# Normalisation in four groups, with the variance summed by ACT, in a twelve-layer decoder kernel

## The chip, the cores and the metric

The kernel runs on one core of a Trainium2 chip. The metric is the device time of one execution in microseconds (us), lower is better. A NeuronCore has a matrix engine (TensorE, PE in the rows; its weight loads are PEld), a vector engine (VectorE, DVE), an activation engine (ScalarE, ACT), GpSimd (POOL) and SyncE (SP), which here issues the transfers. Each runs its own instruction list; they meet through semaphores.

## The reference, cut to what matters

Twelve layers each take a normalised copy of the residual stream `x` (16 batch elements, 128 tokens, 128 features, float32) and add their result to it. The part that the change touches is the normalisation:

```python
def _layernorm(x, axis=-1, eps=1e-05):
    m = jnp.mean(x, axis=axis, keepdims=True)
    v = jnp.var(x, axis=axis, keepdims=True)
    return (x - m) / jnp.sqrt(v + eps)

x = x + _L0_attn_ref(_layernorm(x, axis=-1), ...)     # and eleven more of this form

def _rmsnorm(x, g):                                   # twice inside the third layer
    return x * g * jax.lax.rsqrt(jnp.mean(x * x, axis=-1, keepdims=True) + EPS)
```

The tenth layer has two more layernorms inside it. That makes 14 layernorms and 2 rmsnorms.

## The kernel before, in words

Tokens lie on the 128 partitions. `x` is one SBUF tile of 128 x 16 x 128: 16 batch elements beside each other, each 128 features wide, so a sum over features is a sum along the free dimension. All 16 normalisations call one function, `layernorm`, which takes `x` and leaves two things: `xn`, the normalised values, and `xT`, the same turned so that features lie on partitions, as the next matmuls want it. Each call is a stage of its own: it has its own tiles and semaphores, and at its end all engines meet at a barrier before the next stage begins. Nothing of the next stage runs beside it. Some calls also hand SP a list of weight transfers (`loads`, `prefetch`).

Inside a call the order is written out by hand, with the batch in two halves of 8 elements (1024 columns each):

1. DVE sums each half over features (L260), turns the sums into means (L263) and subtracts them (L266, writes `xn`).
2. ACT squares each half (L283, writes `ln_square`).
3. DVE sums the squares of each half (L269) and turns the sum into a variance plus `eps` (L270).
4. ACT takes the square root (L286). `ACT_TABLE_LOAD` stands in front of the first one where another function's table was in use before.
5. DVE takes the reciprocal (L274) and multiplies, four batch elements at a time (L277).
6. PE turns these four through a matmul with the identity (L297).
7. ACT copies the four from PSUM to `xT`, with a scale and bias per feature where the layer has them (L289).

With `rms=True` step 1 is left out and the squares are of `x` itself.

Of the kernel before, what the change touches and what calls it, by code (L numbers as in the profile page):

```python
# [18 lines left out]
ALU = mybir.AluOpType  # L19
ACT = mybir.ActivationFunctionType  # L20
# [4 lines left out]
AX = mybir.AxisListType  # L25

P = 128
B = 16
T = 128
D = 128  # L30
# [3 lines left out]
GROUP = 4  # L34
GROUPS = B // GROUP
# [81 lines left out]
def wait(eng, sem, value, alone=None):  # L117

    if isinstance(value, int):
        if value > 0:
            eng.wait_ge(sem, value)
        return
    eng.wait_ge(sem, value)
    if alone is not None:
        eng.sem_inc(alone, 1)
# [94 lines left out]
def bcast(ap, axis, n):  # L222

    ap = ap.unsqueeze(axis)
    shape = list(ap.shape)
    shape[axis] = n
    return ap.broadcast_to(shape)
# [4 lines left out]
def layernorm(nc, K, x, xn, xT, scale=None, bias=None, eps=LN_EPS, rms=False, loads=(), prefetch=None):  # L232

    HALVES = (slice(0, B // 2), slice(B // 2, B))
    with Stage(nc) as s:
        sq = s.sb("ln_square", [P, B, D])
        mean, var = s.sb("ln_mean", [P, B]), s.sb("ln_var", [P, B])  # L240
        pt = s.ps("ln_transposed", [P, 4, GROUP, T])
        chain = s.sem("ln_chain")
        centred, squared, summed, std_ready = (s.sem(n) for n in ("ln_centred", "ln_squared", "ln_summed", "ln_std"))
        normed, transposed, loaded = s.sem("ln_normed"), s.sem("ln_transposed_s"), s.sem("ln_weights_loaded")
        src = x if rms else xn
        with s.block() as block:
            @block.sync
            def _(sp):
                for tile, source in loads:
                    sp.dma_start(tile, source).then_inc(loaded, 16)  # L250
                if prefetch is not None:
                    prefetch(sp)
                wait(sp, loaded, 16 * len(loads))

            @block.vector
            def _(dve):
                c = Chain(dve, chain)
                if not rms:
                    for h in HALVES:
                        c.count(dve.tensor_reduce(mean[:, h], x[:, h], AX.X, ALU.add))  # L260
                    for k, h in enumerate(HALVES):
                        c.until(1)
                        c.count(dve.tensor_scalar(mean[:, h], mean[:, h], 1.0 / D, None, ALU.mult))  # L263
                    for k, h in enumerate(HALVES):
                        c.until(1 - k)
                        dve.tensor_tensor(xn[:, h], x[:, h], bcast(mean[:, h], 2, D), ALU.subtract).then_inc(centred, 1)  # L266
                for k, h in enumerate(HALVES):
                    dve.wait_ge(squared, k + 1)
                    c.link(dve.tensor_reduce(var[:, h], sq[:, h], AX.X, ALU.add))  # L269
                    dve.tensor_scalar(var[:, h], var[:, h], 1.0 / D, eps, ALU.mult, ALU.add).then_inc(summed, 1)  # L270
                wait(dve, centred, 0 if rms else 2)
                for k, h in enumerate(HALVES):
                    dve.wait_ge(std_ready, k + 1)
                    c.link(dve.reciprocal(mean[:, h], var[:, h]))  # L274
                    for g in (2 * k, 2 * k + 1):
                        part = slice(GROUP * g, GROUP * g + GROUP)
                        dve.tensor_tensor(xn[:, part], src[:, part], bcast(mean[:, part], 2, D), ALU.mult).then_inc(normed, 1)  # L277

            @block.scalar
            def _(act):  # L280
                for k, h in enumerate(HALVES):
                    wait(act, centred, 0 if rms else k + 1)
                    act.activation(sq[:, h], src[:, h], ACT.Square).then_inc(squared, 1)  # L283
                for k, h in enumerate(HALVES):
                    act.wait_ge(summed, k + 1)
                    act.activation(var[:, h], var[:, h], ACT.Sqrt).then_inc(std_ready, 1)  # L286
                for g in range(GROUPS):
                    act.wait_ge(transposed, g + 1)
                    act.activation(xT[:, GROUP * g:GROUP * g + GROUP], pt[:, g], ACT.Identity,  # L289
                                   bias=bias if bias is not None else 0.0, scale=scale if scale is not None else 1.0)  # L290

            @block.tensor
            def _(pe):
                for g in range(GROUPS):
                    pe.wait_ge(normed, g + 1)
                    for j in range(GROUP):
                        last = pe.transpose(pt[:, g, j], xn[:, GROUP * g + j], K["ident"])  # L297
                    last.then_inc(transposed, 1)
# [839 lines left out]
def l0_attn(nc, K, w, X, XN, XT):  # L1138
    with Stage(nc) as s:
        wqkv, wp, bp = s.sb("w_qkv", [D, 3 * D]), s.sb("w_proj", [D, D]), s.sb("b_proj", [P, D])  # L1140
        layernorm(nc, K, X, XN, XT, loads=[(wqkv[:], w["L0_attn_w_qkv"]), (wp[:], w["L0_attn_w_proj"]), (bp[:], row(w["L0_attn_b_proj"]).broadcast_to([P, D]))])
        dense_attention(nc, K, "l0a", D, 8, XT, wqkv[:, 0:D], wqkv[:, D:2 * D], wqkv[:, 2 * D:], wp[:], X, X, bo=bp[:])


def l1_attn(nc, K, w, X, XN, XT):
    with Stage(nc) as s:
        wqkv, wp, bp = s.sb("w_qkv", [D, 3 * D]), s.sb("w_out", [D, D]), s.sb("b_out", [P, D])
        layernorm(nc, K, X, XN, XT, loads=[(wqkv[:], w["L1_attn_Wqkv"]), (wp[:], w["L1_attn_Wout"]), (bp[:], row(w["L1_attn_bout"]).broadcast_to([P, D]))])
        dense_attention(nc, K, "l1a", D, 8, XT, wqkv[:, 0:D], wqkv[:, D:2 * D], wqkv[:, 2 * D:], wp[:], X, X, bo=bp[:],
                  rope=True, causal=True)  # L1150


def l0_xattn(nc, K, w, X, XN, XT):


    layernorm(nc, K, X, XN, XT)
    sc = float(D) ** -0.5
    with Stage(nc) as s:
# [2146 lines left out]
```

## Time and profile before

| what | us |
|---|---|
| median of 3 runs | 3257.93 (3252.84 to 3259.51) |
| the profiled execution | 3261.06 |
| its span in the profile | 3259.3 |

The span is what the profile covers; the execution's own time is 1.76 us longer. In the rows, L12 is line 12 of the kernel, an idle time in brackets is that of the engine before the instruction with what ended it, and a row with a count (x2) covers that many instructions from the first one's start to the last one's end. `PEq` is PE's sequencer, which is how the barrier between two stages appears.

### The profile page before, as it was taken

To read this page: it belongs to the slowest core of one execution; us is meant where nothing else is said; L and a number is where in the kernel's file an instruction comes from. 1 tells how busy PE (TensorE), PEld (TensorE's weight loads), DVE (VectorE), ACT (ScalarE), POOL (GpSimd) and SP (SyncE) were. 2 spreads that over 40 slices of the span, in tenths; PEclk is the share of its full clock that TensorE was granted. 3 is DMA by queue.
4 is the path that set the end of the run, shared out by engine and by line. 5 is a ranking of instruction groups with operands and counts; after the bars stand their busy time and mean duration, and the time that the engine had idled before them with its cause. 6 is when DMAs were issued, how large, how long until landed. Compare 5 with 4: busy or idle time off the path is not lost. (4 is left out here: it accounts for less than half of the span.)

```text
span 3259.3 us, 39079 instructions
## 1 busy us (share of the span) xinstructions
PE 2052.4 (63%) x12111; PEld 1551.3 (48%) x12111; DVE 2068.3 (63%) x6030; ACT 802.5 (25%) x1393; POOL 860.3 (26%) x726
## 2 busy tenths in 40 slices
PE   5858899686797648999672455555493325000698
PEld 3534488345685327989612344444361114000587
DVE  4744554344555995565524999999417993886454
ACT  3433432233233412111122111111124113011232
POOL 2213233331232731111102121212012862012233
PEclk9958989797898878898775555555595557555699
DMA  1000000000000000000000000000100001000101
GB/s 56 1 2 1 11 16 15 5 1 5 16 20 11 0 0 1 1 1 1 0 1 3 1 1 1 1 1 1 53 1 2 0 7 6 2 0 3 21 21 28
DMA packets 41986, 25.71 MB, mean 8 GB/s; under 512 B 13192, under 2 KB 40139, under 8 KB 41675
## 3 DMA queue, kind: packets, MB, share of 16 engines
q1 hardware_dynamic: 40560, 22.84, 3.1%
q8 instruction: 90, 1.47, 0.2%
q14 instruction: 93, 0.76, 0.1%
q10 hardware_dynamic: 1243, 0.63, 0.1%
HBM read 21.15 MB, written 1.05 MB: 7 GB/s over the span
## 5 line engine op out<-in xcount | busy, mean ns | idle before, releaser
L1628 POOL TENSOR_TENSOR x_residual<-x_residual,gated 128x512 f32<-128x512 f32 x112 | 147.4, 1316 | 346.3 <-DVE gated L1566 314.8
L1488 PEld LDWEIGHTS p_out<-w_out,hidden 128*128 128x128 f32 x1792 | 216.7, 192 | 11.7 <-issue 4.1
L1488 PE MATMUL p_out<-w_out,hidden 128*128 128x128 f32 x1792 | 217.4, 275 | 0.0
L963 DVE TENSOR_REDUCE row_max<-p_scores 128x8 f32<-128x1024 f32 x96 | 113.1, 1220 | 156.7 <-PE p_scores L889 156.7
L2497 PE MATMUL p_expanded<-context,path 77*128 77x128 f32 x32 | 7.2, 425 | 272.9 <-PEq L181 272.9
L1590 DVE SCALAR_TENSOR_TENSOR hidden<-p_mul,b_mul,activated 128x512 f32<-128x512 f32 x144 | 106.5, 750 | 94.4 <-ACT activated L1546 69.1
L634 DVE MATCH_REPLACE8 unsorted_rest<-sorted,unsorted_rest 128x77 f32<-128x77 f32 x768 | 160.5, 228 | 0.0
L1009 ACT ACTIVATE probs_transposed<-p_scoresT 128x512 f32<-128x512 f32 x192 | 110.3, 602 | 199.1 <-PE p_scoresT L897 199.1
L297 PE MATMUL ln_transposed<-constants,x_normed 128*128 128x128 f32 x224 | 51.0, 421 | 160.2 <-DVE x_normed L277 160.2
L627 DVE MAX8 sorted<-unsorted_rest 128x8 f32<-128x77 f32 x1024 | 149.3, 228 | 0.0
L1546 ACT ACTIVATE activated<-p_in,b_in 128x512 f32<-128x512 f32 x144 | 97.2, 687 | 179.9 <-PE p_in L201 168.9
L396 POOL TENSOR_TENSOR probs<-probs,row_max 128x616 f32<-128x616 f32 x32 | 38.9, 1217 | 386.8 <-DVE threshold L651 386.8
L509 PE MATMUL p_misc<-constants,mixed_o 128*128 128x128 f32 x16 | 7.6, 476 | 211.0 <-DVE mixed_o L661 211.0
L1566 DVE TENSOR_TENSOR gated<-p_out,gates 128x512 f32<-128x512 f32 x104 | 72.1, 693 | 103.2 <-PE p_out L1488 103.2
L2497 PEld LDWEIGHTS p_expanded<-context,path 77*128 77x128 f32 x32 | 6.9, 332 | 273.1 <-issue 273.1
L897 PE MATMUL p_scoresT<-constants,shifted_scores 128*128 128x128 f32 x768 | 121.5, 294 | 19.9 <-DVE shifted_scores L971 19.9
L2634 DVE SCALAR_TENSOR_TENSOR part_dve<-v_padded,fir_long,part_dve 128x1024 f32<-128x1024 f32 x64 | 132.6, 2150 | 0.0
L297 PEld LDWEIGHTS ln_transposed<-constants,x_normed 128*128 128x128 f32 x224 | 45.6, 225 | 163.5 <-DVE x_normed L277 163.5
L503 PEld LDWEIGHTS p_misc<-v_and_ones,probs_transposed 77*128 77x128 f32 x512 | 114.2, 332 | 13.8 <-issue 13.6
L503 PE MATMUL p_misc<-v_and_ones,probs_transposed 77*128 77x9 f32 x512 | 111.8, 353 | 9.1 <-DVE x_normed L666 9.1
L897 PEld LDWEIGHTS p_scoresT<-constants,shifted_scores 128*128 128x128 f32 x768 | 87.8, 147 | 61.2 <-DVE shifted_scores L971 31.2
L2931 PE MATMUL p_y<-y_inverse_turned,a_times_x 128*128 128x128 f32 x640 | 116.5, 278 | 0.0
(555 smaller groups left out, 5832.9 us busy)
## 6 DMA issues: line engine op xcount, KB each, us to landing
constants<-in_constants SPq DMA_DIRECT2D x1, 2407.0 KB
w_in_and_mul<-in_L_ffn_w SPq DMA_DIRECT2D x16, 128.0 KB, 2.2
w_in_and_mul<-in_L_ffn_W SPq DMA_DIRECT2D x16, 128.0 KB, 2.2
w_in<-in_L_ffn_w SPq DMA_DIRECT2D x8, 256.0 KB, 5.2
w_out<-in_L_ffn_w SPq DMA_DIRECT2D x8, 256.0 KB, 5.7
w_in_and_mul<-in_L_ffn_rw SPq DMA_DIRECT2D x16, 128.0 KB, 2.2
w_out<-in_L_ffn_w SPq DMA_DIRECT2D x8, 128.0 KB, 2.2
w_out<-in_L_ffn_Wo SPq DMA_DIRECT2D x8, 128.0 KB, 2.2
```

What stands on the lines that cost most here:

```text
L503: last = pe.matmul(p_o[:, hh * (hd + 1):(hh + 1) * (hd + 1)], prT[:, q, h], va[:, j, hh], start=True, stop=True)
L627: last = dve.max(ranked[:, hf, h, 8 * r:8 * r + 8], (work[:, hf, h] if r else pr[:, j, hf, h]))
L634: last = dve.match_replace(work[:, hf, h], ranked[:, hf, h, 8 * r:8 * r + 8], (work[:, hf, h] if r else pr[:, j, hf, h]), NEG)
L897: last = pe.transpose(p_t[:, r % 2, h], pr[:, n % 2, GROUP * r + h], K["ident"])
L963: dve.tensor_reduce(top[:, n % 2, 8 * half:8 * half + 8], p_s[:, 2 * half:2 * half + 2].rearrange("p r h k -> p (r h) k"), AX.X, ALU.max). ...
L1009: act.activation(prT[:, r], p_t[:, r % 2], ACT.Exp, scale=sc).then_inc(S["exped"], 1)
L1488: last = pe.matmul(py[:, u % 2, t], hid[:, u % 2, c, t * P:(t + 1) * P], wo[:, e % 2, c], start=c == 0, stop=c == NC - 1)
L1546: act.activation(acted[:, c % 2], p1[:, c % 2], func, bias=bias).then_inc(S["act_done"], 1)
L1590: ins = dve.scalar_tensor_tensor(hid[:, u % 2, c], p2[:, c % 2], b2[:, e % 2, c:c + 1], acted[:, c % 2], ALU.add, ALU.mult)
L1628: pool.tensor_tensor(part, part, gated[:, u % 2], ALU.add).then_inc(S["added"], 1)
L2634: ins = dve.scalar_tensor_tensor(part_dve[:, b], src, tap, part_dve[:, b], ALU.mult, ALU.add)
L2931: last = pe.matmul(py[:, j, h], t1[:, j, h], yv[:, m, j, h], start=True, stop=True)
```

## The change

The call works in four groups of four batch elements. ACT's Square takes the negative mean as its bias, works on one batch element at a time (16 instructions of 128 columns) and gives the sum of its squares as a second output (`accum_out`); the square root divides by 128 and adds `eps` through its scale and bias. DVE no longer subtracts, squares' sums are no longer its work, and it applies mean and inverse in one operation per batch element. POOL writes `eps` into a one-column tile, and ACT begins with a square root of that tile whose result is not used.

```diff
-    HALVES = (slice(0, B // 2), slice(B // 2, B))
...
+            @block.gpsimd
+            def _(pool):
+                pool.memset(small[:], eps).then_inc(eps_ready, 1)
...
             @block.vector
             def _(dve):
-                c = Chain(dve, chain)
+                def add_up(g):
+                    dve.tensor_reduce(minus_mean[:, group(g)], x[:, group(g)], AX.X, ALU.add).then_inc(summed, 1)
+
+                def finish_mean(g):
+                    dve.wait_ge(summed, g + 1)
+                    dve.tensor_scalar(minus_mean[:, group(g)], minus_mean[:, group(g)], -1.0 / D, None, ALU.mult).then_inc(mean_ready, 1)
+
                 if not rms:
-                    for h in HALVES:
-                        c.count(dve.tensor_reduce(mean[:, h], x[:, h], AX.X, ALU.add))
-                    for k, h in enumerate(HALVES):
-                        c.until(1)
-                        c.count(dve.tensor_scalar(mean[:, h], mean[:, h], 1.0 / D, None, ALU.mult))
-                    for k, h in enumerate(HALVES):
-                        c.until(1 - k)
-                        dve.tensor_tensor(xn[:, h], x[:, h], bcast(mean[:, h], 2, D), ALU.subtract).then_inc(centred, 1)
-                for k, h in enumerate(HALVES):
-                    dve.wait_ge(squared, k + 1)
-                    c.link(dve.tensor_reduce(var[:, h], sq[:, h], AX.X, ALU.add))
-                    dve.tensor_scalar(var[:, h], var[:, h], 1.0 / D, eps, ALU.mult, ALU.add).then_inc(summed, 1)
-                wait(dve, centred, 0 if rms else 2)
-                for k, h in enumerate(HALVES):
-                    dve.wait_ge(std_ready, k + 1)
-                    c.link(dve.reciprocal(mean[:, h], var[:, h]))
-                    for g in (2 * k, 2 * k + 1):
-                        part = slice(GROUP * g, GROUP * g + GROUP)
-                        dve.tensor_tensor(xn[:, part], src[:, part], bcast(mean[:, part], 2, D), ALU.mult).then_inc(normed, 1)
+                    add_up(0)
+                    for g in range(1, GROUPS):
+                        add_up(g)
+                        finish_mean(g - 1)
+                    finish_mean(GROUPS - 1)
+                    dve.wait_ge(mean_ready, GROUPS)
+                for g in range(GROUPS):
+                    dve.wait_ge(std_ready, g + 1)
+                    dve.reciprocal(inv[:, group(g)], std[:, group(g)]).then_inc(inverted, 1)
+                    dve.wait_ge(inverted, g + 1)
+                    for b in range(GROUP * g, GROUP * g + GROUP):
+                        if rms:
+                            last = dve.tensor_scalar(xn[:, b], x[:, b], inv[:, b:b + 1], None, ALU.mult)
+                        else:
+                            last = dve.tensor_scalar(xn[:, b], x[:, b], minus_mean[:, b:b + 1], inv[:, b:b + 1], ALU.add, ALU.mult)
+                    last.then_inc(normed, 1)
 
             @block.scalar
             def _(act):
-                for k, h in enumerate(HALVES):
-                    wait(act, centred, 0 if rms else k + 1)
-                    act.activation(sq[:, h], src[:, h], ACT.Square).then_inc(squared, 1)
-                for k, h in enumerate(HALVES):
-                    act.wait_ge(summed, k + 1)
-                    act.activation(var[:, h], var[:, h], ACT.Sqrt).then_inc(std_ready, 1)
+                act.wait_ge(eps_ready, 1)
+                act.activation(unused[:], small[:], ACT.Sqrt)
+                for g in range(GROUPS):
+                    wait(act, mean_ready, 0 if rms else g + 1)
+                    for b in range(GROUP * g, GROUP * g + GROUP):
+                        last = act.activation(sq[:, b], x[:, b], ACT.Square, bias=0.0 if rms else minus_mean[:, b:b + 1],
+                                              accum_out=var[:, b:b + 1])
+                    last.then_inc(squared, 1)
+                    act.wait_ge(squared, g + 1)
+                    act.activation(std[:, group(g)], var[:, group(g)], ACT.Sqrt, bias=small[:], scale=1.0 / D).then_inc(std_ready, 1)
                 for g in range(GROUPS):
                     act.wait_ge(transposed, g + 1)
```

The copies to `xT` and PE's list stay as they were, `GROUP` is 4 and `GROUPS` is 4.

## Rows read from the trace of the kernel before

**Rows 1.** Busy line of the page, whole span: engine, us, share, instructions
```profile
...
PE 2052.4 (63%) x12111; PEld 1551.3 (48%) x12111; DVE 2068.3 (63%) x6030; ACT 802.5 (25%) x1393; POOL 860.3 (26%) x726
...
```

**Rows 2.** Timeline of the first call: start us, us, engine, line, operation [idle before]
```profile
...
19.12 2.35 DVE L260 TENSOR_REDUCE ln_mean<-x_residual 128x8 f32<-128x1024 f32 x2 [3.15 <-PEq L181]
...
21.39 0.29 DVE L263 TENSOR_SCALAR ln_mean<-ln_mean 128x8 f32<-128x8 f32 x2
...
22.84 2.19 ACT L283 ACTIVATE ln_square<-x_normed 128x1024 f32<-128x1024 f32 x2 [4.44 <-DVE x_normed L266]
...
25.05 1.28 ACT L286 ACT_TABLE_LOAD   x1
...
25.26 1.21 DVE L269 TENSOR_REDUCE ln_var<-ln_square 128x8 f32<-128x1024 f32 x1
26.35 0.21 ACT L286 ACTIVATE ln_var<-ln_var 128x8 f32<-128x8 f32 x1
...
26.66 0.20 DVE L274 RECIPROCAL ln_mean<-ln_var 128x8 f32<-128x8 f32 x1
...
26.90 1.29 DVE L277 TENSOR_TENSOR x_normed<-x_normed,ln_mean 128x512 f32<-128x512 f32 x2
...
27.64 3.68 PE L297 MATMUL ln_transposed<-constants,x_normed 128*128 128x128 f32 x16 [9.70 <-DVE x_normed L277]
...
28.80 0.60 ACT L289 ACTIVATE x_transposed<-ln_transposed 128x512 f32<-128x512 f32 x1 [1.87 <-PE ln_transposed L297]
...
31.36 0.60 ACT L289 ACTIVATE x_transposed<-ln_transposed 128x512 f32<-128x512 f32 x1 [0.26 <-PE ln_transposed L297]
...
32.68 2.05 PE L870 MATMUL p_shared<-x_transposed,w_qkv 128*128 128x512 f32 x2 [1.36 <-PEq L181]
...
```

**Rows 3.** Groups of instructions by shape, DVE: count | busy us, mean ns
```profile
...
L269 DVE TENSOR_REDUCE ln_var<-ln_square 128x8 f32<-128x1024 f32 x32 | 38.9, 1216 | 8.5 <-ACT ln_square L283 8.5
...
L2013 DVE TENSOR_SCALAR ctx_weighted<-context_transposed,w_cq_c_q 128x1232 f32<-128x1232 f32 x1 | 0.9, 914 | 0.0
...
L192 DVE TENSOR_SCALAR weights_cut_off<-w_in_and_mul 128x256 int32<-128x256 int32 x2 | 0.6, 284 | 0.0
...
```

**Rows 4.** Timeline of the first call without a mean: first and last on ACT
```profile
...
209.44 2.00 ACT L283 ACTIVATE ln_square<-x_normed 128x1024 f32<-128x1024 f32 x2 [0.71 <-PEq L181]
...
217.02 1.28 ACT L289 ACTIVATE x_transposed<-ln_transposed,g 128x512 f32<-128x512 f32 x2 [0.17 <-PE ln_transposed L297]
...
```

**Rows 5.** Timeline of the second call without a mean, the same of ACT
```profile
...
402.14 2.00 ACT L283 ACTIVATE ln_square<-latent_residual 128x1024 f32<-128x1024 f32 x2 [1.76 <-PEq L181]
...
404.16 1.28 ACT L286 ACT_TABLE_LOAD   x1
...
410.57 0.69 ACT L289 ACTIVATE x_transposed<-ln_transposed,g 128x512 f32<-128x512 f32 x1 [0.17 <-PE ln_transposed L297]
...
```

**Rows 6.** Groups of instructions by shape, ACT: count | busy us, mean ns
```profile
...
L286 ACT ACT_TABLE_LOAD x11 | 14.1, 1283 | 0.2
...
L286 ACT ACTIVATE ln_var<-ln_var 128x8 f32<-128x8 f32 x32 | 6.7, 208 | 9.7 <-DVE ln_var L270 9.5
...
L283 ACT ACTIVATE ln_square<-latent_residual 128x1024 f32<-128x1024 f32 x2 | 2.0, 1048 | 1.8 <-PEq L181 1.8
...
L2712 ACT ACTIVATE squares<-q 128x2048 f32<-128x2048 f32 x1 | 1.9, 1910 | 0.8 <-PEq L181 0.8
...
L1330 ACT ACTIVATE probs<-probs 128x128 f32<-128x128 f32 x3 | 0.9, 310 | 1.7 <-DVE probs L1337 1.7
...
```

**Rows 7.** Timeline of ACT alone at one of the scans
```profile
...
2496.37 3.90 ACT L2158 ACTIVATE decay<-delta,a 128x2048 f32<-128x2048 f32 x2
```

**Rows 8.** Timeline of POOL alone at the program's start
```profile
...
0.24 0.10 POOL L3298 MEMSET const-float32-0.0<- 128x1 f32 x1 [0.24 <-issue]
...
```

**Rows 9.** Windows around another call's end: us, busy (count) by engine, PEclk
```profile
...
849.20:853.60 4.40, 3.29 (x16) 3.05 (x16) 2.04 (x5) 2.28 (x4) 0.00 (x0) 0.68 0.05 6
853.60:855.60 2.00, 1.64 (x15) 1.67 (x15) 1.64 (x3) 1.14 (x2) 1.13 (x1) 0.96 0.00 0
...
```

More of the change, by code:

```diff
@@ L232, in layernorm, with group @@
 def layernorm(nc, K, x, xn, xT, scale=None, bias=None, eps=LN_EPS, rms=False, loads=(), prefetch=None):
-    HALVES = (slice(0, B // 2), slice(B // 2, B))
     with Stage(nc) as s:
         sq = s.sb("ln_square", [P, B, D])
-        mean, var = s.sb("ln_mean", [P, B]), s.sb("ln_var", [P, B])
+        minus_mean, var, std, inv = (s.sb(n, [P, B]) for n in ("ln_minus_mean", "ln_var", "ln_std", "ln_inverse"))
+        small, unused = s.sb("ln_eps", [P, 1]), s.sb("ln_unused", [P, 1])
         pt = s.ps("ln_transposed", [P, 4, GROUP, T])
[L242 to L245, printed above, removed]
+        eps_ready, summed, mean_ready, squared, std_ready, inverted, normed, transposed, loaded = (s.sem("ln_" + n) for n in (
+            "eps_ready", "summed", "mean_ready", "squared", "std_ready", "inverted", "normed", "transposed_s", "weights_loaded"))
+        def group(g):
+            return slice(GROUP * g, GROUP * g + GROUP)
         with s.block() as block:
@@ L287, in _ @@
                 for g in range(GROUPS):
                     act.wait_ge(transposed, g + 1)
-                    act.activation(xT[:, GROUP * g:GROUP * g + GROUP], pt[:, g], ACT.Identity,
+                    act.activation(xT[:, group(g)], pt[:, g], ACT.Identity,
                                    bias=bias if bias is not None else 0.0, scale=scale if scale is not None else 1.0)
```

## The prediction

> **What bounds the kernel now.** I read the page first, then the timeline of one call, then the groups of instructions for prices. The page says that no engine is full: PE and DVE are each busy for 63% of the span, ACT for 25% [rows 1]. So the kernel is bound by chains inside its stages, and shares of busy time don't price this change. The reader is to see the chain of a normalisation in its timeline [rows 2]. It begins with DVE's first reduction at 19.12 us and ends with ACT's last copy at 31.36 + 0.60 = 31.96: 12.84 us. PE's first matmul of the next stage starts at 32.68, 0.72 later, released by the barrier, and it reads what the copies wrote. So the call lies open on the path from end to end, and what it loses or gains the kernel does.
>
> Inside, DVE carries nearly all of it: reduction, mean, subtraction, the two reductions of squares, then reciprocal and multiply. ACT waits 4.44 us for its first Square. The table load (25.05 to 26.33) sits beside DVE's second reduction of squares (25.26 to 26.47), and the reciprocal starts at 26.66 behind that reduction in DVE's order. The load is hidden.
>
> L269 ran 32 times [rows 3], two per call, so there are 16 calls; 14 have a mean. The two without one begin with the Squares: the first takes 209.44 to 218.30, 8.86 us [rows 4]; the second 402.14 to 410.57 + 0.69, 9.12 us [rows 5]. All 16 make 14 x 12.84 + 8.86 + 9.12 = 198 us, 6% of the span. That is what can move.
>
> **The change, part by part.** I lay out the new call from its start (0) to the end of its last copy.
>
> *Start of a call with a mean.* DVE's two reductions of 1024 columns take 2.35 us, one of that size alone 1.216 [rows 2, 3]: neighbours overlap by 0.08. A 512-column operation takes 0.69 (two multiplies in 1.29, overlap added). Two reductions of 512 thus end at 1.29, the first mean (0.17, out of 0.29 for two) at 1.38, and ACT sees it some 0.04 later, as the multiply at 26.90 follows the reciprocal's end at 26.86 through a semaphore. Beside it ACT loads its table, 1.283 us where it must (11 of 16 calls [rows 6]), then takes the unused root, 0.21: ready at 1.4. POOL's memset of one column, 0.10 [rows 8], is hidden beside the load. I take 1.45 for the first Square. The later means come every 0.75 us or so, ahead of ACT; DVE's subtraction and its reductions of squares are gone.
>
> *Squares.* Without a per-partition operand ACT takes 310 ns for 128 columns and 1910 for 2048 [rows 6]: 0.833 ns a column. Two of 1024 take 2.00 where one alone takes 1.048 [rows 4, 6], so neighbours overlap by 0.10. With a per-partition operand two of 2048 take 3.90 [rows 7], 2.00 each with that overlap; less 1920 columns that is 0.40 for 128. From start to start: 0.30 with the mean as bias, 0.21 without. So the 16 Squares cost 4.8 us without their sums, against 2.19 for two large ones.
>
> *The summed output* has no row here. Call what it adds per Square r. Below: nothing, if the sum leaves with the Square. If it is a small instruction of its own, its nearest row is ACT's smallest, 128x8 in 208 ns [rows 6]: overlapping on both sides it adds 0.11, waiting for the Square's last column but overlapping the next one 0.21, and overlapping neither side 0.31. I take 0.19: a sum can't be read before its last column, which puts it near 0.21, but no semaphore stands between. Ends kept: 0 and 0.31.
>
> *Roots.* Each group's root waits for its own Square (0.10 of lost overlap and 0.04 of hand-over) and takes 0.208 + 0.09 for its bias column, 0.20 from start to start. A group is 4 x (0.30 + r) + 0.34 = 1.54 + 4r. DVE's part per group (below, 1.36) is shorter, PE's 16 transposes took 3.68 [rows 2], 0.92 a group: ACT sets the pace.
>
> *Tail behind the last root.* Reciprocal to multiply takes 0.24 (26.66 to 26.90 [rows 2]), 0.04 ahead of it. DVE's operation on 256 columns took 284 ns without per-partition scalars, one on 1232 columns with two of them 914 [rows 3]; at half of DVE's 1.03 ns a column (1.216 for 1024, 0.69 for 512) the 976 columns between are 508 and two scalars 122. For 128 columns with two: 284 - 66 + 122 = 340, from start to start 0.26; four take 1.12. From a multiply's end (26.90 + 0.69) to the copy (28.80) were 1.21, the copy is 0.60. ACT's copies of the first three groups (1.8 us) fit into the 2.6 us before the last. Tail: 3.21.
>
> *Sum.* With a mean: 1.45 + 6.16 + 16r + 0.10 + 3.21 = 10.92 + 16r, against 12.84: -1.92 + 16r. Without a mean, first call: start 0.3 (memset, hand-over, unused root), four groups of 4 x (0.21 + r) + 0.34, one scalar less in the tail but 0.69 for the copy (3.06): 8.18 + 16r against 8.86. Second: the load now stands in front of the first Square, uncovered, +1.09: 9.27 + 16r against 9.12. All together 14 x (-1.92) - 0.68 + 0.15 + 256r = -27.4 + 256r. It breaks even at r = 0.107. With r = 0.19: +21 us. On the profiled execution's 3261.06 that is 3282; the runs' median lies 3.1 lower, so I say 3279.
>
> The rows say that the load is followed at once by its instruction: it ends at 26.33, the root starts at 26.35 [rows 2]. The Trainium skill (ScalarE: Activation LUTs, What ACT_TABLE_LOAD costs) adds a drain of about 1.38 us to each load; by it the first Square would start at 2.83 in ten calls and 1.38 later in one, +15 in the sum. The trace doesn't agree, and I leave it out.
>
> The rows price a 128-column ACT instruction at 0.21 from start to start because neighbours overlap. The Trainium skill (VectorE: DVE Perf Modes, The TRN2 errata) speaks against cutting one tile into many: it gives ScalarE 224 cycles and one per column at 1.2 GHz, an estimate of 0.293 each, and asks for 512 columns or more. By it the 32 Squares without a bias would cost 2.7 us more in the sum.
>
> **The rivals.**
>
> *The sum comes free with the Square* (the other side). For it: DVE's long chain really goes, and nothing in the rows shows a second instruction. Against it: no row shows it free either. At r = 0 each call with a mean is 1.9 us shorter: -27, 3231. It decides from r below 0.08 (faster by over 0.2%).
>
> *The sum overlaps on both sides* (r near 0.11): +1, 3259. ACT's extra instructions then eat what DVE gave up, and nothing shows.
>
> *PE's clock.* Around another call's end the granted clock was 0.68, and 0.96, nearly 2.4 GHz, in the next two microseconds, with 1.64 us of matmul in them [rows 9], behind sixteen transposes without a break. In groups 2.3 us apart PE works 0.92 of each; if the clock then stays at 1.2 GHz, such a start takes some 1.6 us longer. At every call that would be 26 us on top; the rows show it for one, and a call whose clock doesn't rise there has nothing to lose. With it, or with r above 0.25: 3295 to 3310.
>
> *The unused root doesn't do what it says.* It brings the load forward, but the load was hidden before, so it gains nothing with a mean and costs 1.09 in one call. That is in the sum.
>
> **How the numbers follow.** A measurement tells about 0.2% from no change, 6.5 us, or r within 0.025 of break-even. Forecast, r from 0.135 to 0.25 (3265 to 3295): 0.59. Overlap on both sides, within 0.2%: 0.13. Free or nearly: 0.18. Slower still: 0.10. The forecast's own range is 3265 to 3295. The whole range takes 3247 to 3302 (r from 0.07 to 0.28): it leaves out most of the free case and the far end of the slow one. Faster 0.18, same 0.13, slower 0.69.
>
> **What the changed profile would show.** ACT's instructions per call: whether a second kind stands behind each Square, and how far one Square starts from the next (0.49 with a mean). The first Square 1.45 us after DVE's first reduction; a group every 2.3 us; the last root near 10.8, the last copy's end near 13.96. A copy to `xT` of group 0 only behind the last root. The load first in the second call without a mean, with the Squares behind it. I am wrong if Squares start 0.30 apart, if DVE's four operations take over 2.3 us and set the pace, or if time moves outside these calls.

## The result, and the profile after

| | median us | runs | span of the profiled execution |
|---|---|---|---|
| before | 3258.51 (3252.84 to 3259.51) | 4 | 3259.3 |
| after | 3276.80 (3274.07 to 3276.98) | 4 | 3275.2 |

The ratio is 1.0058, 95% interval 1.004 to 1.0075: slower by some 18 us, where 3279 was forecast. The number came out, the sum behind it did not. The calls were to be 21 us longer and are 7 us shorter; 22.6 us went to work that the change doesn't touch.

The page's busy line (it answers to [rows 1]): ScalarE has 73 us more, VectorE 36 less.

```profile
PE 2078.4 (63%) x12111; PEld 1555.9 (48%) x12111; DVE 2032.4 (62%) x6218; ACT 875.3 (27%) x1921; POOL 856.0 (26%) x742
```

The first call after, as a timeline (it answers to [rows 2]); left out are most of the Squares and their reads, which repeat the first three pairs:

```profile
19.25 1.28 ACT L291 ACT_TABLE_LOAD   x1 [0.68 <-PEq L181]
19.29 1.28 DVE L264 TENSOR_REDUCE ln_minus_mean<-x_residual 128x4 f32<-128x512 f32 x2 [3.14 <-PEq L181]
...
20.68 0.40 ACT L295 ACTIVATE ln_square<-x_residual,ln_minus_mean 128x128 f32<-128x128 f32 x1
20.99 0.19 ACT L295 ACTIVATION_READ_ACCUMULATOR ln_square<-x_residual,ln_minus_mean 128x1 f32 x1
21.08 0.39 ACT L295 ACTIVATE ln_square<-x_residual,ln_minus_mean 128x128 f32<-128x128 f32 x1
...
21.37 0.18 ACT L295 ACTIVATION_READ_ACCUMULATOR ln_square<-x_residual,ln_minus_mean 128x1 f32 x1
21.46 0.39 ACT L295 ACTIVATE ln_square<-x_residual,ln_minus_mean 128x128 f32<-128x128 f32 x1
...
22.36 0.30 ACT L299 ACTIVATE ln_std<-ln_var,ln_eps 128x4 f32<-128x4 f32 x1
...
22.77 0.18 DVE L279 RECIPROCAL ln_inverse<-ln_std 128x4 f32<-128x4 f32 x1 [0.67 <-ACT ln_std L299]
...
22.98 1.12 DVE L285 TENSOR_SCALAR x_normed<-x_residual,ln_minus_mean,ln_inverse 128x128 f32<-128x128 f32 x4
...
24.15 1.12 PE L310 MATMUL ln_transposed<-constants,x_normed 128*128 128x128 f32 x4 [6.03 <-DVE x_normed L285]
24.23 0.30 ACT L299 ACTIVATE ln_std<-ln_var,ln_eps 128x4 f32<-128x4 f32 x1
...
25.94 1.11 PE L310 MATMUL ln_transposed<-constants,x_normed 128*128 128x128 f32 x4 [0.67 <-DVE x_normed L285]
...
27.96 0.30 ACT L299 ACTIVATE ln_std<-ln_var,ln_eps 128x4 f32<-128x4 f32 x1
28.17 1.55 ACT L302 ACTIVATE x_transposed<-ln_transposed 128x512 f32<-128x512 f32 x3
...
30.83 0.60 ACT L302 ACTIVATE x_transposed<-ln_transposed 128x512 f32<-128x512 f32 x1 [1.11 <-PE ln_transposed L310]
```

A second instruction does stand behind each Square. It starts at 20.99, 0.09 before the Square ends (20.68 + 0.40 = 21.08), and the next Square starts at 21.08, 0.10 before the read ends: it overlaps on both sides. From Square to Square it is 0.38 to 0.40, from root to root 1.87. By ScalarE's groups (count, busy us, mean ns, idle us before; they answer to [rows 6]):

```profile
L295 ACT ACTIVATE ln_square<-x_residual,ln_minus_mean 128x128 f32<-128x128 f32 x192 | 74.0, 386 | 3.3 <-DVE ln_minus_mean L268 3.3
...
L295 ACT ACTIVATION_READ_ACCUMULATOR ln_square<-x_residual,ln_minus_mean 128x1 f32 x192 | 35.8, 186 | 0.0
```

The call runs from 19.25 to 31.43, 12.18 us against 12.84. TensorE's sixteen transposes, one row of 3.68 us in [rows 2], are four groups with pauses of 0.7 us. In the second call without a mean the load stands in front (ACT's timeline; it answers to [rows 5]):

```profile
404.33 1.28 ACT L291 ACT_TABLE_LOAD   x1 [1.75 <-PEq L181]
405.62 0.20 ACT L291 ACTIVATE ln_unused<-ln_eps 128x1 f32<-128x1 f32 x1
405.73 0.29 ACT L295 ACTIVATE ln_square<-latent_residual 128x128 f32<-128x128 f32 x1
```

That call has 10.51 us against 9.12, the other one without a mean 9.21 against 8.86.

To see where the time went, both timelines were cut into the 16 calls (from the first operation of VectorE or ScalarE to the end of the last copy) and the stages behind them. The table holds differences in us from the profiled execution of before, for after and for the experiments. "5th" is the stage behind the fifth call; the sparse attention is the 10th, the alignment path the 15th. A line's terms, with the 0.1 or 0.2 us ahead of the first call, make the difference of the spans.

| kernel | 16 calls | 4th | 5th | 6th | 7th | 10th | 15th | other ten | span |
|---|---|---|---|---|---|---|---|---|---|
| after | -6.9 | +3.5 | +1.7 | -2.5 | +4.4 | +7.7 | +4.1 | +3.6 | +15.9 |
| before_again | +0.5 | +2.2 | -0.1 | -2.9 | -0.1 | -0.7 | +0.1 | -3.5 | -4.4 |
| before_moved | +0.5 | +1.3 | +0.2 | -4.1 | -0.1 | +7.4 | +4.4 | +5.0 | +14.8 |
| before_moved_dve | +0.3 | +2.3 | 0.0 | -2.3 | -0.2 | +7.5 | +3.7 | -1.7 | +9.5 |
| before_dve_46 | +0.2 | +2.2 | 0.0 | +0.1 | 0.0 | -0.1 | -0.4 | +0.7 | +2.7 |
| after_dve_20 | -6.9 | +3.6 | +2.1 | -2.9 | +4.4 | -0.3 | +0.6 | +4.8 | +5.3 |
| after_filled | -10.0 | +4.2 | +1.8 | -1.8 | +4.6 | +8.4 | +2.6 | +4.1 | +13.7 |
| after_bunched | +33.9 | +0.4 | +0.1 | -2.7 | +2.2 | +7.2 | +2.9 | -3.3 | +40.7 |
| after_warm | -13.3 | +2.5 | +2.1 | -5.3 | +1.6 | +0.1 | -1.1 | +2.7 | -10.9 |
| shared_40 | -21.7 | +3.1 | +0.2 | -2.5 | +2.2 | -0.1 | -0.3 | +7.2 | -11.8 |
| shared_warm | -22.7 | +1.9 | +1.1 | -4.5 | +0.1 | -0.1 | +0.3 | -2.9 | -27.0 |
| before_warm | -5.5 | +1.0 | +0.9 | -1.2 | +3.0 | -0.4 | +0.3 | -1.9 | -4.0 |

The two largest places are VectorE's and neither is in a normalisation. In the sparse attention VectorE stops behind two of sixteen MAX8 (each writes 8 values out of 77 per partition) that don't depend on each other. VectorE's timeline at one trip of the loop, before:

```profile
1915.06 2.33 DVE L627 MAX8 sorted<-probs 128x8 f32<-128x77 f32 x16
```

and after:

```profile
1920.16 0.37 DVE L640 MAX8 sorted<-probs 128x8 f32<-128x77 f32 x2
1921.81 2.06 DVE L640 MAX8 sorted<-probs 128x8 f32<-128x77 f32 x14 [1.28 <-issue]
```

"issue" says that no semaphore, no buffer and no transfer of data was waited for. The theory that I set out to test: the change makes the engines' instruction lists longer (12 more on VectorE in a call with a mean, 10 in one without, so 116 at the tenth call's end; 33 more on ScalarE with the reads), loops that stand further back stand elsewhere in the list, and the engine waits for its instructions there (the **list theory**). For the 4th to 7th stage, where TensorE's busy time grew, a second: the transposes in groups with pauses cost the stages behind them their clock (the **clock theory**). The rivals: scatter between executions, and the forecast's own, a sum that costs 0.19 us per Square.

### The profile page after: what moved, and what is told of

Its sections match the earlier page's. It is cut to its first block and busy times, and to the rows that moved or that the text cites. A ratio compares the mean times of both kernels' runs of the same rounds, so it can differ in the third digit from the quotient of the medians.

```text
span 3275.2 us, 39811 instructions
## 1 busy us (share of the span) xinstructions
PE 2078.4 (63%) x12111; PEld 1555.9 (48%) x12111; DVE 2032.4 (62%) x6218; ACT 875.3 (27%) x1921; POOL 856.0 (26%) x742
## 5 line engine op out<-in xcount | busy, mean ns | idle before, releaser
L310 PE MATMUL ln_transposed<-constants,x_normed 128*128 128x128 f32 x224 | 62.4, 434 | 142.3 <-DVE x_normed L285 134.9
L516 PE MATMUL p_misc<-v_and_ones,probs_transposed 77*128 77x9 f32 x512 | 111.8, 353 | 15.9 <-DVE x_normed L679 15.9
```

The costliest lines, as they stand in the source:

```text
L516: last = pe.matmul(p_o[:, hh * (hd + 1):(hh + 1) * (hd + 1)], prT[:, q, h], va[:, j, hh], start=True, stop=True)
```

## The experiments

**1. How far do stages move by themselves?** before_again is the kernel before, unchanged.

> The kernel before, unchanged, once more: how far the stages move between two executions of one program. In the trace of after, the 16 calls together are 7.1 us shorter than before and the work between them 22.8 us longer; +7.7 lie in the sparse attention behind the tenth call, +4.1 in the alignment path behind the fifteenth, +3.5 and +4.4 behind the fourth and the seventh, and -2.5 behind the sixth. If these are scatter between executions, some of them show here as well, 2 us or more in a stage. If they belong to the changed program, every stage stays within 1 us of the first trace and the sum within 4 us.

One run took 3256.7 us. The 6th stage moved by -2.9, the 4th by +2.2, the first (among the other ten) by -3.8; the sparse attention and the alignment path stayed. So "every stage within 1 us" fell for three stages, which can't be charged to the change below some 4 us. For the rest this is one more execution only, and some of the kernels below move single stages further: the 9th by -7.7 in after_bunched (the same 2938 matmuls take 6.5 us less), the 11th by +3.0 in before_moved (its 675 matmuls take 2.7 us more). So what is said of a stage below rests on several kernels that agree.

**2. The lists alone.** Idle instructions in the kernel before, where the engine waits anyway: GpSimd in a block of its own, VectorE behind its last multiply, ScalarE ahead of the Squares (without a mean, behind them):

```diff
+            @block.gpsimd
+            def _(pool):
+                pool.engine_nop()
...
+                for _ in range(10 if rms else 12):
+                    dve.engine_nop()
...
+                    for _ in range(33 if here else 0):
+                        act.sem_inc(pad, 1)
```

> The kernel before with instructions that do nothing, put into each call where the engine waits anyway: 12 on VectorE (10 without a mean), 33 on ScalarE, GpSimd's place in the block. They make each engine's list exactly as long at every later stage as the change does; no operation of a normalisation is changed. The list theory (loops that stand elsewhere in the engines' lists stall at their ends) expects the sparse attention behind the tenth call +7 us, with VectorE's pause of some 1.3 us in each trip of its loop, the alignment path behind the fifteenth +4, the calls themselves within 0.3 us each, in all 1.003 to 1.005. The clock theory alone (the stages lose because TensorE's transposes come in groups) expects 0.999 to 1.002 and no change in those two stages.

3277.9 us, ratio 1.0055 (1.0038 to 1.0072): as slow as the change, with no operation of a normalisation changed and calls within 0.5 us each. The sparse attention has its +7.4 us with the same pause, the alignment path +4.4.

> As the kernel before_moved, but with the idle instructions on VectorE alone (12 in a call, 10 without a mean); ScalarE's and GpSimd's lists are those of the kernel before. If VectorE's list alone decides, the sparse attention behind the tenth call keeps its +7 us, with the pause behind two MAX8 in each trip; if ScalarE's or GpSimd's list decides, it falls back to within 1 us of the kernel before. The same question for the alignment path behind the fifteenth call (+4.4 with all three lists): +4 if it is VectorE's list, under 1 if it is one of the others.

One run, 3270.55 us: VectorE's list alone keeps both, +7.5 and +3.7. In the alignment path it isn't one long pause: VectorE waits a little longer ahead of each operation that writes the tile `taken`. The groups of instructions of that stage (count, busy us, mean ns, idle us before), before:

```profile
L2455 DVE TENSOR_TENSOR taken<-path_row,diag_and_up 16x256 f32<-16x256 f32 x76 | 31.5, 415 | 21.2 <-DVE path_row L2442 13.3 <-ACT left_row L2471 7.5 <-POOL cost_then_path L2477 0.4
```

and of before_moved_dve:

```profile
L2457 DVE TENSOR_TENSOR taken<-path_row,diag_and_up 16x256 f32<-16x256 f32 x76 | 32.8, 431 | 25.6 <-DVE path_row L2444 14.8 <-POOL cost_then_path L2483 10.4 <-POOL cost_then_path L2479 0.4
```

The same 25.6 us of waiting and 430 ns stand in after. So the 10th and the 15th stage, 11.8 of the 22.6 us, are the place of VectorE's loops in its list; that is shown.

**3. Where in the list?** One line at the program's start, where VectorE waits for the first load, in after (20) and in before (46):

```diff
+                for _ in range(20):
+                    dve.engine_nop()
                 dve.wait_ge(loaded, 48)
```

> The kernel after, with 20 idle instructions more on VectorE, at the program's start, where it waits for the first load. In the compiled lists the pause lies at a multiple of 64 instructions: the loop begins 8 instructions ahead of number 2240 = 35 x 64 and VectorE pauses there. With 20 more it begins 52 ahead of the next multiple, with some 8 us of work in between. The theory of a border every 64 instructions expects the pause gone and the sparse attention 7 us shorter than in after, the whole 1.0025 to 1.0045 against the kernel before. If any longer list costs, or the pause comes from elsewhere, the stage stays within 1 us of after's and the whole at 1.005 to 1.008.

3266.93 us, 1.0022 (1.0013 to 1.0032). A longer list made the kernel after faster: the sparse attention is back at -0.3, the alignment path at +0.6. The same trip of the loop, VectorE's timeline:

```profile
1920.09 2.33 DVE L640 MAX8 sorted<-probs 128x8 f32<-128x77 f32 x16
```

> The kernel before with 46 idle instructions on VectorE at the program's start, nothing else. The loop of the sparse attention then begins 14 instructions ahead of a multiple of 64 (in after: 8). The theory of the border expects the pause behind 8 MAX8 in place of 2 and shorter by the work of six, 6 x 0.146 us: 1.28 - 0.88 = 0.4 us in each of seven trips, +2.8 us in the stage. A theory that the pause goes with the number of instructions added (12 a call there, 116 in all) expects no pause, or one at the same place.

One run, 3263.81 us, and no pause at all, -0.1 us: the border every 64 instructions fell. What fits all these runs is a border at number 2240 of the compiled list (8 behind the loop's head in the three kernels that pause, 78 behind it in this one, 124 in before).

The traces show what happens there. The page counts the transfers that fetch instructions, before and after:

```profile
q14 instruction: 93, 0.76, 0.1%
q14 instruction: 103, 0.84, 0.1%
```

They carry 8 KB each and follow the loop: six in a trip of before, before_dve_46 and after_dve_20, seven in the three kernels that pause. In after, two stand at the start of the trip shown above, from 1917.57 to 1918.06 and from 1920.02 to 1920.53. VectorE begins the trip 1.43 behind the end of the first (1919.49) and goes on with its MAX8 1.28 behind the end of the second (1921.81). In before the second runs from 1914.88 to 1915.43, while VectorE still has instructions up to the border 124 behind the head. So the pause stands behind a fetch, and what the place of the loop decides is whether there is work to hide it. Borders every 128 instructions fit the counts: with the heads at 2116, 2162 and 2252 the loop then touches five such stretches and has six transfers, with the head at 2232 six and seven. shared_40 below bears this out: its head is at 2344 and it has seven transfers as well, but the next border (2368) is 24 behind its head, with all sixteen MAX8 (2.33 us) ahead of it, and there is no pause.

The Trainium skill (Advanced Engine Details and Errata, ISA Cache) gives an engine (TensorE apart) 32 KB for its instructions, in two lines of 256 each. By it a loop longer than 512 can't stay there whole; this one has 565 in the list. The trace agrees in that every trip fetches anew; lines of that size it doesn't show, since its transfers are 8 KB each, half of such a line. None of this explains the alignment path: its loops are short, and its whole stage has two of these transfers in every kernel. Why that one is sensitive stays open.

**4. The sum's price.** after_no_sums drops one operand:

```diff
-                        last = act.activation(sq[:, b], x[:, b], ACT.Square, bias=0.0 if rms else minus_mean[:, b:b + 1],
-                                              accum_out=var[:, b:b + 1])
+                        last = act.activation(sq[:, b], x[:, b], ACT.Square, bias=0.0 if rms else minus_mean[:, b:b + 1])
...
+                pool.memset(var[:], 12800.0)
```

> The kernel after without the Squares' summed output; the variances are a constant that GpSimd writes, so the numbers are not those of a normalisation and what depends on the data may run otherwise. It prices the sum. If the read of the sum costs 0.08 us from Square to Square, as the trace of after reads, a call with a mean is 16 x 0.08 = 1.3 us shorter, 10.8 us. If the forecast's 0.19 were right it would be 3.0 us shorter, 9.1.

ACT's timeline in the first call:

```profile
20.46 1.28 ACT L296 ACTIVATE ln_square<-x_residual,ln_minus_mean 128x128 f32<-128x128 f32 x4
21.77 0.30 ACT L299 ACTIVATE ln_std<-ln_var,ln_eps 128x4 f32<-128x4 f32 x1
21.97 1.26 ACT L296 ACTIVATE ln_square<-x_residual,ln_minus_mean 128x128 f32<-128x128 f32 x4
```

Four Squares in 1.28, the first 0.40 of it, are 0.29 from start to start; groups start 1.51 apart in place of 1.87. A call with a mean is 1.49 us shorter than in after, 1.49 / 16 = 0.093 a Square: the prediction's r, what the sum adds per Square, is 0.09. The forecast's 0.19 would have been 3.0. (Its one run took 3253.76 us. Its values are not those of a normalisation, so its whole time and most of its stages aren't compared.)

**5. The clock.** Windows of the 7th stage and of the 5th (us, busy by engine with counts, and behind them TensorE's granted clock). Before:

```profile
784.44:840.77 56.33, 40.32 (x242) 38.47 (x242) 18.15 (x51) 7.96 (x15) 11.97 (x9) 0.73 0.00 0
411.26:574.82 163.56, 153.74 (x928) 137.33 (x928) 81.60 (x132) 47.05 (x80) 57.79 (x44) 0.96 0.06 15
```

After:

```profile
785.96:846.69 60.73, 44.76 (x242) 42.92 (x242) 18.13 (x50) 7.95 (x14) 11.96 (x9) 0.63 0.00 1
414.84:580.13 165.29, 156.26 (x928) 139.30 (x928) 81.45 (x131) 47.02 (x79) 57.71 (x44) 0.94 0.05 15
```

In the 7th the same 242 matmuls take 4.44 us longer at a mean granted clock of 0.63 than at 0.73 (the clock has two levels, 0.50 and 1.00, which are 1.2 and 2.4 GHz), and that is the stage's whole +4.4; in the 5th it is 2.5 for +1.7. Is it the pauses?

```diff
+                pe.wait_ge(std_ready, 1)
                 for g in range(GROUPS):
+                    for _ in range((5, 1, 1, 1)[g] if rms else (5, 2, 2, 2)[g]):
+                        pe.transpose(filler[:], K["ident"], K["ident"])
                     pe.wait_ge(normed, g + 1)
```

> The kernel after, with TensorE turning the identity into a spare PSUM bank in the pauses of its transposes: five times ahead of the first group, twice ahead of each later one (once without a mean). Nobody reads them. The clock theory expects the stage behind the fourth call to fall back by some 3 us and that behind the seventh by some 4, 6 to 9 us in all, so 1.0025 to 1.004 against the kernel before, with TensorE's granted clock behind the seventh call at 0.73 in place of 0.63. The list theory, or a clock that is set by what the stages themselves do, expects no fall: 1.005 to 1.008.

3274.21 us, 1.0039 (1.0027 to 1.0052). The whole fell into the clock theory's range, but not for its reason: the 4th, 5th and 7th stage stayed at +4.2, +1.8 and +4.6. What fell are the calls, by 3.1.

```diff
+                pe.wait_ge(normed, GROUPS)
                 for g in range(GROUPS):
-                    pe.wait_ge(normed, g + 1)
```

> The kernel after, but TensorE waits for all four groups before its first transpose, so that the sixteen run in a row as in the kernel before. Each call gets longer by the transposes that no longer lie beside ScalarE's work, some 2 to 3 us, 30 to 45 in all. The stages behind it tell: if the grouping of the transposes costs them their clock, the stage behind the fourth call, in after +4.9, and that behind the seventh, +4.4, fall back to within 1.5 us of the kernel before. If they keep their +4 and +5, the grouping is not the cause.

One run, 3301.77 us; the calls are 2.5 each longer than in after. The 4th and the 5th stage fall back to +0.4 and +0.1, the 7th only halfway, to +2.2. Its windows:

```profile
799.08:857.57 58.49, 42.52 (x242) 40.67 (x242) 18.16 (x50) 7.96 (x14) 11.94 (x9) 0.67 0.00 1
424.67:588.36 163.69, 153.53 (x928) 137.18 (x928) 81.50 (x131) 47.05 (x79) 57.82 (x44) 0.96 0.05 15
```

Then TensorE was kept at work to the call's end, on top of after_dve_20, and in the kernel before in the same way (seven times ahead of its sixteen transposes, six behind):

```diff
+                pe.wait_ge(squared, 1)
                 for g in range(GROUPS):
+                    for _ in range((7, 1, 1, 1)[g] if rms else (7, 3, 3, 2)[g]):
+                        pe.transpose(filler[:], K["ident"], K["ident"])
...
+                for _ in range(6):
+                    pe.transpose(filler[:], K["ident"], K["ident"])
```

> The kernel after with the 20 idle instructions of after_dve_20 (which took the sparse attention's pause away), and TensorE kept at work through the end of each call: it turns the identity into a spare bank seven times ahead of the first group, three, three and two times in the pauses (once each without a mean) and six times behind the last group. Nobody reads them. If it is TensorE's pauses inside and behind the call that cost the stages behind the fourth, fifth and seventh call their clock (in after some +1.5, +1.8 and +4.5 against repeated runs of the kernel before), these three fall back to within 1 us and the whole reaches 0.999 to 1.001 against the kernel before, the calls no longer than in after. If the clock comes later for another reason (the moment at which the stage's own work begins), they stay within 1.5 us of after's and the whole stays at 1.001 to 1.003.

3246.57 us, 0.9969 (0.9956 to 0.9982): better than either theory said, and not where I said. The 7th stage falls to +1.6, the 4th by 1.1, the 5th stays at +2.1. Of the 16 us against after_dve_20, 6.5 are in the calls; in the other ten, which I hadn't named, the first stage gives 3.1 and the 13th 1.9, the 16th takes 2.3 back.

> The kernel before with the same help: TensorE turns the identity seven times ahead of its sixteen transposes and six times behind them; VectorE's, ScalarE's and GpSimd's lists are as they were. If the change lost a clock that the kernel before had, the kernel before has little to gain: 0.998 to 1.0005, and stages four to seven within 1.5 us. If a low clock at the start of a stage is a cost of both kernels, and help there is worth as much to either, it gains what after_warm gained over after_dve_20, 0.5%: 0.994 to 0.997.

3252.01 us, 0.9977 (0.9968 to 0.9986), between the two expectations: the kernel before gains too, half as much, 5.5 us of it in the calls, and its 7th stage gets 3.0 longer although its transposes stand in a row. So a low clock around a call is a cost of both kernels, and which stage pays depends on more than the groups. The 5th stage alone divides: at most 0.2 us in the five kernels whose transposes stand in a row without fillers (before_again, before_moved, before_moved_dve, before_dve_46, after_bunched) and in shared_40, whose sixteen take one row of 4.73 us in that call, +1.7 to +2.1 in the four whose groups stand apart (after, after_filled, after_dve_20, after_warm), though fillers stood in the pauses of two of them. after_no_sums agrees (its sixteen take one row of 4.50 us in that call, +0.2). The two kernels that have fillers around a row, or around one that is broken once, lie between (before_warm +0.9, shared_warm +1.1), so the groups are not all of it.

**6. A version that beats both.** ScalarE's 1.87 us a group sets the call's pace, so VectorE takes every fourth sum:

```diff
+                def fourth(g):
+                    b = GROUP * g + GROUP - 1
+                    dve.scalar_tensor_tensor(sq[:, b], x[:, b], 0.0 if rms else minus_mean[:, b:b + 1], x[:, b],
+                                             ALU.add, ALU.mult, accum_out=var[:, b:b + 1]).then_inc(fourth_ready, 1)
```

> The kernel after, but VectorE takes the square and the sum of every fourth batch element, as the sum of (x - mean) times x, which is the same sum; ScalarE keeps three Squares a group. With 40 idle instructions on VectorE at the start, so that no loop stands where after's stood. In after a group takes ScalarE 1.87 us: four Squares 0.38 apart and the root. With three it is 1.5; VectorE then has 1.12 for the four applied elements, 0.22 for the inverse, and about 0.35 for the new operation, 1.7 a group. A call gets 0.4 to 0.7 us shorter than in after, all sixteen 6 to 11, the whole 0.998 to 1.001 against the kernel before. If the summed output costs VectorE as much again as the operation, VectorE's 2.0 a group is the new bound, the calls are no shorter than in after, and the whole is 1.002 to 1.004.

3249.2 us, 0.9976 (0.9966 to 0.9985). VectorE's timeline, at the first group:

```profile
22.21 0.35 DVE L281 SCALAR_TENSOR_TENSOR ln_square<-x_residual,ln_minus_mean 128x128 f32<-128x128 f32 x1
22.48 0.08 DVE L281 DVE_READ_ACCUMULATOR ln_square<-x_residual,ln_minus_mean 128x1 f32 x1
22.48 0.35 DVE L281 SCALAR_TENSOR_TENSOR ln_square<-x_residual,ln_minus_mean 128x128 f32<-128x128 f32 x1
```

On VectorE too the read is an instruction of its own, 0.08, and it lies beside the next operation: 0.27 from start to start. ScalarE's roots are 1.48 apart, and a call is 0.93 us shorter than in after (14.8 in all), more than expected.

> shared_40 and TensorE kept at work as in after_warm: seven turns of the identity ahead of the first group, one in each pause (none without a mean), six behind the last group. after_warm took 16 us off after_dve_20: about 8 in the calls, where the last groups' transposes ran at the higher clock, and about 8 in the stages. If both add up, the whole is 0.992 to 0.995 against the kernel before. If the shorter calls leave the clock no time to rise before the last group, the calls stay as in shared_40 and the whole is 0.995 to 0.998.

3238.0 us, 0.9945 (0.9933 to 0.9957), the fastest here. The whole adds up, at the slow end of that range, but not as expected: the calls stay nearly as in shared_40, 0.9 us shorter in all, as the other theory had it (and after_warm's own calls had given 6.5, not the 8 that the expectation goes by), and 13.8 us come from the stages, 6.1 of them from the 9th and 3.1 from the first, which the expectation hadn't named.

## Why the prediction came out, and why not

**What bounds the kernel** was right for a call: it lies open on the path, and its 12.18 us are what the next stage starts behind.

**The start, the Squares, the tail** came out to 0.1 us. The first Square starts 1.39 behind VectorE's first reduction (1.45 forecast); Squares without their sums are 0.29 apart (0.30); the four applied elements take 1.12 (1.12); from the last root's end to the last copy's end are 28.26 to 31.43, 3.17 (3.21). (One term of the applied elements has a slip: 976 columns at half of 1.03 ns are 503, not 508, which is 5 ns an operation.) The copies of the first three groups stand behind the last root, as said.

**The summed output** is the term that was mis-sized: r is 0.09, not 0.19. So Squares stand 0.38 to 0.40 apart and not 0.49, groups 1.87 and not 2.3, and the last copy ends 12.18 behind the call's start and not 13.96. It is a small instruction of its own, 186 ns in the mean, as the second case had it, but "a sum can't be read before its last column" was the wrong reason to choose 0.19 over 0.11: the read is issued into the Square's end, as any neighbour is. The rival "the sum overlaps on both sides" was right about it. With r = 0.093 the forecast's own formulas give 10.92 + 1.49 = 12.4 for a call with a mean (12.18 measured) and -27.4 + 256 x 0.093 = -3.6 for all sixteen (-6.9): faster by a little, on the other side of the break-even at 0.107.

**The unused root** did what was said: the load hidden with a mean, in front in the second call without one, 1.39 longer there (9.27 + 1.49 - 9.12 = 1.6).

**What was not in the sum** is the step that failed: the claim that what the calls lose or gain the kernel does. The calls gave 7 us and the stages took 22.6. The prediction named this as a sign of being wrong itself ("if time moves outside these calls"). Shown: 11.8 are VectorE's longer list (experiments 2 and 3), 7.7 of them a pause behind a fetch of instructions. The 7th and 5th stage, 6.1 us, are TensorE's clock, by its rows; that the row of transposes cut into groups brings it about is shown for most of the 5th (1.6 us given back by after_bunched, 1.5 by after_no_sums and shared_40) and only in part for the 7th (2.2 of 4.4). That is the rival "PE's clock", at two calls, not at every one. Of the other 4.7, the 4th and the 6th stage (+3.5 and -2.5) lie near what the kernel before does between executions; 1.4 lie behind the 14th call, and they are TensorE's clock too: the same 176 matmuls take 28.57 us in place of 27.18, at a mean granted clock of 0.85 in place of 0.95. before_moved and before_warm have the 0.85 as well, with their transposes in a row, and before_moved_dve has not, so there it isn't the groups; what brings it stays open.

So 3279 was reached with +21 in a place that gave -7, and nothing for places that took 23: two errors that nearly cancel, which is luck.

## What to carry to other kernels

A change that adds instructions to an early stage moves every later loop in its engine's list, and that can cost as much as the change is worth (11.8 us here, against 6.9 gained in the calls); put the same number of idle instructions into the old kernel before believing that the new operations are slow, and try a few shifts. Price a small instruction that follows another on the same engine with overlap on both sides unless a semaphore stands between. Where TensorE waits through a short serial stretch, idle turns of the identity into a spare bank are cheap to try on either version.

## What was not expected

- 188 idle instructions on VectorE (116 of them ahead of the sparse attention), each hidden behind other work, made the kernel's span 9.5 us longer; 20 more at the start of after took 10.6 away.
- The read of an accumulator is a separate instruction: 186 ns on ScalarE, 0.08 us on VectorE, of which ScalarE shows 0.09 from start to start and VectorE some 0.01, if its operation of 0.35 us is set beside the applied elements' (0.27 against 0.26, (1.12 - 0.34) / 3).
- TensorE's idle transposes paid 0.5% in after_warm against after_dve_20 and 0.2% in the kernel before. In after_warm 6.5 of the 16 us lie inside the calls; in before_warm the calls give 5.5 and the stages take 1.7 back.
